# Recurrent LSTM products as three fp32r products of a split state, with a cell's input and forget terms in one operation

### What does this kernel compute?

```python
def step(carry, x_t):                      # i, f, gg, o are split from g
    h, c = carry
    g = x_t @ Wih.T + h @ Whh.T + bias
    c = sigmoid(f) * c + sigmoid(i) * tanh(gg)
    h = sigmoid(o) * tanh(c)
...
for p in range(1, 4 + 1):
    nw = 128 // p
    wins = h[:, :nw * p, :].reshape(B * nw, p, 128)
    last = lstm_last(Wih[p-1], Whh[p-1], bih[p-1], bhh[p-1], wins)
    h = h.at[:, arange(nw) * p + p - 1, :].set(last)
...
x = x + gnn0(...); x = x + gnn1(...); x = x + lstm_gcn(...); x = x + attention(...)
```

### What does the change do?

For p = 2 and p = 4 the recurrent weights are split once into a high part (fp32r) and a low one, by ScalarE or VectorE and GpSimd (U2H, U4H, U2L, U4L). After each step but the last, ScalarE copies h to an fp32r tile (rH) and VectorE forms h minus that (rL). TensorE then makes three fp32r products per gate in place of one plain one: first eight with the high part of h (rH), then four with the low part (rig, rfo). The products of p = 3 stay plain. In every cell with s > 0 the two VectorE operations (ti+1)*tg and (tf+1)*c become one over twice the columns, as ti and tf now lie side by side, and tg and c too. The constants' steps and all times of PLAN are new, so the engines' order differs in places throughout.

```diff
--- before.py
+++ after.py
+SPLIT_REC = (2, 4)
...
                 pe += [at + "xig", at + "xfo"]
             if s:
-                pe += [at + "rig", at + "rfo"]
+                pe += ([at + "rH"] if p in SPLIT_REC else []) + [at + "rig", at + "rfo"]
         act += [at + "i", at + "g"] + ([at + "f"] if s else []) + [at + "o", at + "tc"]
-        dve += ([at + "ig", at + "fc"] if s else []) + [at + "c", at + "h"]
+        if p in SPLIT_REC and not last:
+            act += [at + "rH"]
+        dve += ([at + "igfc"] if s else []) + [at + "c", at + "h"]
+        if p in SPLIT_REC and not last:
+            dve += [at + "rL"]
         if last and stage == "lstm":
...
+        "act": ["fh0", "Wg0H", "semH", "U2H", "W2H", "W1H"],
...
+            "2.1xfo": (77766, 73524, 82014, 84846), "2.1rH": (78828, 75642, 82722, 86942),
+            "2.1rig": (79772, 76586, 83666, 87886), "2.1rfo": (80008, 76822, 84610, 89047),
...
+            "4.1rH": (121730, 108465, 116816, 121250), "4.1rig": (122911, 109069, 117296, 122210),
+            "4.1rfo": (123031, 109189, 117416, 122330), "4.2xig": (127066, 110315, 118477, 123363),
...
+        WhhH, WhhL = ({p: sb(f"Whh{part}{p}", [4 * P], F32R) for p in SPLIT_REC} for part in "HL")
...
-        tc, c2 = per_chain("tc", [COLS]), flat_of(e2)
-        ig, fc = ([t[:, k * COLS // 2:(k + 1) * COLS // 2] for t in u2] for k in range(2))
-        tf, hs = ([t[:, k * COLS // 2:(k + 1) * COLS // 2] for t in flat_of(e1)] for k in range(2))
+        tc, c1 = per_chain("tc", [COLS]), flat_of(e2)
+
+        tif, tgc, igfc = ti, tg, u2
+        hs = [t[:, COLS // 2:COLS] for t in flat_of(e1)]
...
+        n2 = 2 * GB * (P // 3)
+        tif2, tgc2 = ([t[:, 0:2 * n2] for t in z_flat[k::2]] for k in range(2))
+        igfc2 = [t[:, 2 * n2:4 * n2] for t in z_flat[1::2]]
+        to2, tc2, hs2 = to[0::2], tc[0::2], flat_of(e1)[1::2]
+
+        rec_H, rec_L = ({p: [flat_phases(t, 0, 1) for t in x] for p, x in zip((2, 3, 4), tiles)}
+                        for tiles in ((x2H, x3H, x4H), (x2L, x3L, x4L)))
...
+                elif step[0] == "U":
+                    p = int(step[1])
+                    pool.wait_ge(*after_const("act" if p == 2 else "dve", step[:2] + "H"))
+                    g.tensor_tensor(WhhL[p][:, :], WhhT[:, p - 2, :], WhhH[p][:, :], ALU.subtract).then_inc(done, 1)
...
                 last = slice(s, s + (P // p - 1) * p + 1, p)
-                if what == "ig" or (what == "c" and s == 0):
+                cc = c_[:, 0:n] if p == 1 else tgc_[:, n:2 * n]
+                if what == "c" and s == 0:
                     dve.wait_ge(*after(stage, "act", c, at + "g"))
-                    v.scalar_tensor_tensor(out=(ig_ if s else cc)[:, 0:n], in0=ti_[:, 0:n], scalar=1.0,
-                                           in1=tg_[:, 0:n], op0=ALU.add, op1=ALU.mult).then_inc(done, 1)
-                elif what == "fc":
+                    v.scalar_tensor_tensor(out=cc, in0=tif_[:, 0:n], scalar=1.0, in1=tgc_[:, 0:n],
+                                           op0=ALU.add, op1=ALU.mult).then_inc(done, 1)
+                elif what == "igfc":
                     dve.wait_ge(*after(stage, "act", c, at + "f"))
-                    v.scalar_tensor_tensor(out=fc_[:, 0:n], in0=tf_[:, 0:n], scalar=1.0,
-                                           in1=cc[:, 0:n], op0=ALU.add, op1=ALU.mult).then_inc(done, 1)
+                    v.scalar_tensor_tensor(out=igfc_[:, 0:2 * n], in0=tif_[:, 0:2 * n], scalar=1.0,
+                                           in1=tgc_[:, 0:2 * n], op0=ALU.add, op1=ALU.mult).then_inc(done, 1)
                 elif what == "c":
-                    dve.wait_ge(*after(stage, "dve", c, at + "fc"))
-                    v.scalar_tensor_tensor(out=cc[:, 0:n], in0=fc_[:, 0:n], scalar=0.5,
-                                           in1=ig_[:, 0:n], op0=ALU.mult, op1=ALU.add).then_inc(done, 1)
+                    dve.wait_ge(*after(stage, "dve", c, at + "igfc"))
+                    v.scalar_tensor_tensor(out=cc, in0=igfc_[:, n:2 * n], scalar=0.5, in1=igfc_[:, 0:n],
+                                           op0=ALU.mult, op1=ALU.add).then_inc(done, 1)
...
+                if step[-2:] == "rL":
+                    full, high, low = (t[:, 0:GB * (P // 2)] for t in (hs[c], rec_H[2][c], rec_L[2][c]))
+                    dve.wait_ge(*after("lstm", "act", c, step[:3] + "rH"))
+                    v.tensor_tensor(low, full, high, ALU.subtract).then_inc(done, 1)
+                    return
...
+                if step[-2:] == "rH":
+                    act.wait_ge(*after("lstm", "dve", c, step[:3] + "h"))
+                    a(rec_H[2][c][:, 0:GB * (P // 2)], hs[c][:, 0:GB * (P // 2)], ACT.Copy).then_inc(done, 1)
+                    return
...
-                which, dst = {"i": (I, ti), "g": (G, tg), "f": (F, tf), "o": (O, to)}[what]
+                which, dst = {"i": (I, ti[c]), "g": (G, tg[c]), "f": (F, tif[c][:, n:]), "o": (O, to[c])}[what]
...
-                pe.wait_ge(*after("last", "dve", c, f"{p}.{s - 1}h"))
+                which_gates = {"rH": (I, G, F, O), "rig": (I, G), "rfo": (F, O)}[what]
+                if what == "rH":
+                    pe.wait_ge(*after_const("pool", f"U{p}L"))
+                    pe.wait_ge(*after("last", "act", c, f"{p}.{s - 1}rH"))
+                else:
+                    pe.wait_ge(*after("last", "dve", c, f"{p}.{s - 1}rL"))
                 at_0 = s % 2 * n
-                places = [(which, half_bank[which][:, at_0:at_0 + n]) for which in {"rig": (I, G), "rfo": (F, O)}[what]]
-                recurrent_products(places, WhhT[:, p - 2, :], hs[c][:, 0:n]).then_inc(done, 1)
+                places = [(which, half_bank[which][:, at_0:at_0 + n]) for which in which_gates]
+                if what == "rH":
+                    high_products(places, WhhH[p], WhhL[p], rec_H[p][c], ()).then_inc(done, 1)
+                else:
+                    low_products(places, WhhH[p], rec_L[p][c], True).then_inc(done, 1)
```

More of the change, by code:

```diff
@@ L72 @@
     "const": {
[L73 to L79, removed]
+        "pe": ["warm1", "colsum", "warm0"],
+        "act": ["fh0", "Wg0H", "semH", "U2H", "W2H", "W1H"],
+        "dve": ["warm", "fst", "fag", "half", "fve", "identr", "ebH", "out0", "in0", "colsum", "rsL", "ebL", "in1",
+                "a_in", "out1", "bgH", "a_out", "biasH", "U4H", "biasL", "W4H", "bgL", "gb", "w2", "W3H", "gbIF",
+                "gbO", "w2r", "w2b", "w1", "w1r", "maskr"],
+        "pool": ["zero", "ones", "ident", "frs", "dg", "fnb", "sem0", "sem1", "Wg0L", "semL", "U4L", "W1L", "U2L",
+                 "W4L", "W2L", "W3L"],
     },
@@ L107 @@
         "const": {
-            "warm1": (1370,), "warm0": (4279,), "colsum": (8051,),
+            "warm1": (1370,), "colsum": (6400,), "warm0": (6822,),
         },
         "front": {
[L111 to L116, removed]
+            "outb": (8650, 12438, 10226, 13960), "inb": (9318, 12906, 15284, 19648),
+            "hT": (9786, 13520, 18352, 21337), "in": (10694, 14428, 18792, 21777),
+            "gates": (11550, 15752, 20116, 22712), "out": (16640, 17496, 23600, 24456),
+            "z0": (25312, 32047, 38184, 46205), "z1": (26438, 32575, 38712, 46733),
+            "z2": (27266, 33403, 39540, 49085), "z3": (27794, 33931, 40068, 51389),
+            "sem": (29149, 35286, 41484, 52805),
         },
         "gcn": {
-            "q": (39974, 44696, 54265, 60671), "w0": (43760, 46518, 56743, 63149), "w1": (45630, 48535, 59783, 66190),
-            "w2": (55855, 50479, 62261, 68841),
+            "q": (40596, 45317, 56405, 63333), "w0": (44382, 47261, 58696, 65109), "w1": (48197, 49613, 61035, 67171),
+            "w2": (50501, 51917, 64221, 69463),
         },
         "lstm": {
[5 rows of a table removed]
[5 rows of a table added]
         },
         "pair": {
[3 rows of a table removed]
[3 rows of a table added]
         },
         "last": {
[5 rows of a table removed]
[7 rows of a table added]
         },
         "att": {
[5 rows of a table removed]
[5 rows of a table added]
         },
@@ L150 @@
         "const": {
-            "fh0": (9332,), "semH": (10245,), "Wg0H": (16974,), "W1H": (25721,), "W2H": (49128,),
+            "fh0": (7265,), "Wg0H": (15287,), "semH": (17044,), "U2H": (27559,), "W2H": (33696,), "W1H": (39833,),
         },
         "front": {
[6 rows of a table removed]
[6 rows of a table added]
         },
         "gcn": {
-            "qH": (42165, 45786, 55355, 61761), "y0": (44898, 47681, 57880, 64465),
-            "hin": (57130, 52623, 63436, 69931),
+            "qH": (42740, 46407, 57495, 64423), "y0": (47326, 48399, 60180, 66318),
+            "hin": (52510, 54558, 65311, 71100),
         },
         "lstm": {
[7 rows of a table removed]
[7 rows of a table added]
         },
         "pair": {
[4 rows of a table removed]
[4 rows of a table added]
         },
         "last": {
[10 rows of a table removed]
[11 rows of a table added]
         },
         "att": {
```

(109 more changed lines are left out.)

### Where does the old version spend its time?

The page is one execution under the profiler, slowest core; times in us unless marked ns, Lnnn a source line. Parts: engine busy times, 40 slices in busy tenths (PEclk is TensorE's granted clock), DMA queues, the critical chain, the costliest instruction groups (busy, mean ns, idle before and its releaser), DMA issues.

```text
span 157.5 us, 2879 instructions; the slowest of 8 cores (156.4 to 157.9 us)
## 1 busy us (share of the span) xinstructions
PE 146.8 (93%) x929; PEld 122.6 (78%) x929; DVE 124.0 (79%) x431; ACT 120.6 (77%) x321; POOL 30.3 (19%) x54
## 2 busy tenths in 40 slices
PE   6989989699999999999999999899999998989991
PEld 2455556598899998889899988689899998756681
DVE  2594999879957172886998698987697999898994
ACT  3068789996795829988997676845979999989980
POOL 1193155032653008300000000000000032133000
PEclk9999999999999999999999999999999999999999
DMA  3688910000000000000000000000000000000125
GB/s 79 171 195 188 305 52 6 0 0 0 0 6 0 0 0 6 0 0 0 4 0 0 0 2 0 4 0 2 0 0 4 0 0 4 0 0 2 33 77 158
DMA packets 7183, 5.12 MB, mean 32 GB/s; under 512 B 768, under 2 KB 6144, under 8 KB 7168
## 3 DMA queue, kind: packets, MB, share of 16 engines
q1 hardware_dynamic: 7168, 4.94, 11.8%
HBM read 3.89 MB, written 1.05 MB: 31 GB/s over the span
## 4 chain that ended last, share of the span: by engine, by line
PE 59%; ACT 14%; DVE 13%; DMA 5%; POOL 3%; SPq 2%; issue 2%; DVEq 0%; POOLq 0%; ACTq 0%
PE bank L1103 14%; PE bank L1089 7%; PE bank L1097 7%; PE bank L1091 7%; DMA xin<-in_x 5%; ACT h L846 4%; PE bank L1056 3%; ACT z L907 3%; PE bank L1064 2%; PE bank L1083 2%; PE bank L1078 2%; POOL rs L494 2%; PE bank L1045 2%; DVE xin L833 2%; DVE st L565 2%
## 5 line engine op out<-in xcount | busy, mean ns | idle before, releaser
L907 ACT ACTIVATE z<-bank,gb 128x128 f32<-128x128 f32 (+3 forms) x102 | 42.2, 459 | 8.2 <-PE bank L1103 5.1
L1103 PE MATMUL bank<-e,WhhT 128*128 128x128 f32 (+2 forms) x160 | 29.5, 331 | 0.1
L494 POOL TENSOR_TENSOR rs<-ve,half 128x4 f32<-128x4 f32 (+1 forms) x17 | 17.2, 1011 | 53.4 <-DVE ve L576 46.0
L1103 PEld LDWEIGHTS bank<-e,WhhT 128*128 128x128 f32 x160 | 23.3, 191 | 3.8 <-DVE e L774 0.3
L1089 PE MATMUL bank<-hH,WihH 128*128 128x256 f32 (+2 forms) x72 | 22.1, 324 | 0.2 <-ACT z L907 0.2
L846 ACT ACTIVATE h<-x,nb,rs 128x128 f32<-128x128 f32 x48 | 20.0, 486 | 2.7 <-POOL nb L498 2.7
L1091 PE MATMUL bank<-hH,WihL 128*128 128x256 f32 (+2 forms) x72 | 20.5, 299 | 0.0
L1097 PE MATMUL bank<-hL,WihH 128*128 128x256 f32 (+2 forms) x72 | 17.0, 300 | 0.0
L1089 PEld LDWEIGHTS bank<-hH,WihH 128*128 128x128 f32 x72 | 13.6, 189 | 1.1 <-ACT z L907 0.6
L1091 PEld LDWEIGHTS bank<-hH,WihL 128*128 128x128 f32 x72 | 13.6, 189 | 0.5
L846 ACT ACTIVATE h<-xin,nb,rs 128x128 f32<-128x128 f32 x16 | 6.7, 483 | 7.2 <-POOL nb L498 7.1
(11 more groups left out here) (143 smaller groups left out, 341.4 us busy)
## 6 DMA issues: line engine op xcount, KB each, us to landing
xin<-in_x SPq DMA_DIRECT2D x8, 128.0 KB, 5.8
WihT<-in_wih_t SPq DMA_DIRECT2D x1, 1024.0 KB, 11.5
out<-xin SPq DMA_DIRECT2D x8, 128.0 KB, 1.8
WhhT<-in_whh_t SPq DMA_DIRECT2D x1, 768.0 KB, 9.0
rows_bc<-in_rows SPq DMA_DIRECT2D x1, 320.0 KB, 6.3
mats<-in_sem_gcn_w SPq DMA_DIRECT2D x1, 320.0 KB, 9.6
graph_t<-in_graph SPq DMA_DIRECT2D x1, 256.0 KB, 5.2
attW<-in_att_w SPq DMA_DIRECT2D x1, 64.0 KB, 8.2
```

Of the source, the lines that this page charges most:

```text
L494: return g.tensor_tensor(rs[c][:, of], ve[c][:, 0, of], half[:, of], ALU.pow)
L907: return a(dst, src, ACT.Tanh, bias=gb[:, p - 1, which:which + 1], scale=(1.0 if which == G else 0.5) * (1.0 if p == 1 else 0.5))
L1103: ins = mm_(dst, weights[:, which * P:(which + 1) * P], x_, start=False, stop=True, skip_group_check=True)
```

### How long did it take before?

| | |
|---|---|
| median of 3 runs | 161.16 us (160.3 to 161.32) |
| profiled execution | 159.68 us, its cores' spans 156.4 to 157.9 us |
| granted TensorE clock | 0.998 to 1.000 on every core |
| PE busy | 146.8 us (93%), 929 instructions |
| PEld (weight loads) busy | 122.6 us (78%), 929 |
| DVE busy | 124.0 us (79%), 431 |
| ACT busy | 120.6 us (77%), 321 |
| POOL busy | 30.3 us (19%), 54 |

### What did the forecast say?

TensorE was taken to set the pace in the targeted stretch, with the chain of waits through its products. 161.2 + 3.9 (TensorE's net) + 1.5 (all else) = 166.6, less some falling into idle time: 166.2 us, range 162.3 to 170.5.

### Did it help?

Run time went up by 3.4%.

The changed kernel takes 165.95 us (median of 4 runs, 165.08 to 168.1); the kernel before took 161.24 us beside it (160.3 to 162.33). The ratio is 1.0335, with a 95% interval of 1.0283 to 1.0387: 3.35% slower, inside the forecast range.

The account below looks back on a forecast made before the run.

Parts of the forecast that it names:

- Layer two: 0.35 us gained per chain, 1.4 us in all: Layer two's recurrent products: twelve fp32r take about 1.41 us against 1.76 for four plain; four chains gain 1.4 us.
- Layer four: a cell 1.33 us instead of 0.89, twelve cells 5.3 us: Layer four's recurrent products of 128 columns: twelve split ones cost 0.44 us more per cell, 5.3 us over twelve cells.
- taken off 0.4: After 125 us some of TensorE's addition falls into its idle time, so 166.6 us becomes 166.2.
- The weight load probably sets the narrow products' pace: Layer four's split products: 128 columns save nothing over 256, about 0.115 us each, probably paced by one weight load per product.
- Copy and subtraction: 1.5 us with all else: Recurrent steps: sixteen ScalarE copies and VectorE subtractions, 4 us or more on two engines, partly hidden; +1.5 us, merge included.
- The merged operation gives back under 0.1 us per cell: LSTM cells: merging two cell operations was taken as a gain of under 0.1 us per cell, within the +1.5 us.
- Nothing for the reordered plan: New order of steps: counted as zero, since the forecast saw no bound moved.
- The way to the other side: Layer four's narrow products every 0.06 us, 0.72 per cell: about 159.3 us; chance of faster by over 1%: 0.07.

### Why was the prediction right, and where it was not?

The main cause of the slowdown is TensorE's work in layer four. The split makes twelve fp32r products of 128 columns out of four plain ones, and a narrow one costs nearly as much as a wide one (0.112 us against 0.118): 1.34 us per cell instead of 0.89. A plain product of 128 columns leaves two records 0.11 us apart, each with a weight load of its own, so a cell went from eight such instructions to twelve at one pace. With the copy and the subtraction left in and the plain products put back in layer four alone, the kernel took 1.0167 of the time before instead of 1.0335, and layer four's stretch (last cast for it to last residual add) fell from 30.58 to 27.07 us.

- **Layer two: 0.35 us gained per chain, 1.4 us in all.** Right by starts: twelve products of 256 columns take 1.41 us where four plain ones took 1.76. With layer four split and layer two not, the stretch that holds layer two was 82.08 us against the changed kernel's 80.73, so 1.35 us is what it gave, with its own copies and subtractions in it.
- **Layer four: a cell 1.33 us instead of 0.89, twelve cells 5.3 us.** The cost per cell was right (1.34). That all of it lands in the time was not: exchanging products alone moved the stretch by 3.5 us with the copy and subtraction present, and by 3.8 us without them (25.68 to 29.48). The other 1.5 to 1.8 us did not reach the end, where the forecast had taken off 0.4. In the first of these pairs TensorE's busy time in the stretch grew by 4.2 us and its idle time fell by 0.7. The products of only ten of the twelve cells lie in it; those of the other two, 0.9 us more by their starts, lie in the stretch ahead, which did not grow by more than 0.1 us. Why it took them up is not shown.
- **The weight load probably sets the narrow products' pace.** With 64 columns instead of 128 the starts stayed 0.111 us apart, so columns do not set it. Weight loads are 0.11 us apart as well, one to a product; that the load itself, and no other cost per product, is the limit was not separated. The Trainium skill, "TensorE: Matmul & The Clock Gate", section "LDWEIGHTS (loading the stationary operand)", has a load take its columns over 1.2 GHz, for 128 columns an estimate of 107 ns. By that rule, the trace agrees at the full clock: the loads start 0.111 us apart. At a granted clock of 0.50 they and the products of 64 columns started 0.21 us apart, twice as far; there the measurement decides. The same page's section "Back-to-back issue gap" has 81 ns per product of 128 columns in a sustained stream; the runs here measure 0.112 us for fp32r, and they decide.
- **Copy and subtraction: 1.5 us with all else.** Close for these two alone, not for all else: 1.4 us of the stretch with plain products, 1.1 us with split ones. A copy took 0.31 us where 0.26 was assumed. Whether they cost by lengthening a step, state to copy to products, or by filling ScalarE was not separated: with plain products ScalarE was busy for 22.6 of the stretch's 25.7 us without them and for 24.5 of 27.1 with them.
- **The merged operation gives back under 0.1 us per cell.** This step failed, in sign. The merged operation alone, in the old order, made the kernel 1.0078 of the time before (1.0023 to 1.0133) and longer by 0.9 us in the stretch of LSTM layers one to three and by 0.7 us in that of layer four. The forecast counted VectorE's busy time; what lies between the forget gate and the cell state grew from an operation of 284 ns to one of 421, which is the likely reason.
- **Nothing for the reordered plan.** This step failed too. The changed kernel with all recurrent products plain still took 25.68 us for layer four against 23.83: 0.7 us of it the merged operation, by the run that had it alone, and the other 1.2 us the new order, if the two add up. Which exchange of steps costs it was not tried.

Layer four's stretch in sum: 0.66 (merged operation) + 1.19 (order) + 1.39 (copy and subtraction, 27.07 - 25.68) + 3.51 (products, 30.58 - 27.07) = 6.75 us. It closes by construction, as each term is the distance between two neighbouring kernels. Ahead of it the merge cost 0.9 us and layer two's split gives about 1.3 back; the rest, down to the measured loss of 4.7 us, is gained in starts, the front of the kernel and its end, and how much of that is scatter is not shown. The forecast of 166.2 us came near the measured 165.95 partly by luck: too much for the products met nothing for the order and a gain for the merge. The products of both layers came to about 3.5 - 1.3 = 2.2 us where 3.5 were forecast, all else to about 1.4 + 1.6 + 1.2 = 4.2 us where 1.5 were, and the remaining 1.7 us, gained in starts and at the ends of the kernel, stood in no term of the forecast. The way to the other side, narrow products 0.06 us apart, was a pair's start and no rate: no unbroken run had it.

### What carries over to other kernels?

Price a split of one product into three by the distance of starts in an unbroken run of the same width and type, not by columns: here 0.12 us at 256 columns and 0.11 at 128 and at 64, against 0.44 and 0.22 for a plain fp32 product, so the split pays at 256 columns and costs at 128. Before two operations are merged, look whether one of them was made ahead of the last input: the merge then saves busy time and lengthens the wait behind that input. Two fixed instructions on one engine, the same in every variant, make a ruler that other parts' jitter does not touch; it separated terms of half a microsecond where the ratios had intervals of 0.5 to 1% to either side.

### What did the runs show that was not expected?

With fewer columns the kernel lost time through the clock. With the recurrent products of layer four cut from 128 to 64 columns, their starts stayed 0.11 us apart and TensorE stayed busy for all of 125 to 145 us on the core shown, but its granted clock, 1.00 up to 120 us, was 0.64 in 125 to 135 us and 0.50 in 135 to 145 us, and the kernel took 1.1168 of the time before (1.1062 to 1.1275), 8% more than with full columns. At the lower level a product of 256 columns went out every 0.21 us instead of 0.12. What the engine did before the fall was only this: the same instructions at the same pace with half the columns in the recurrent ones. The fall came on all eight cores between 120 and 130 us; with all 128 columns no core of the profiled execution showed one between 105 and 150 us. Whether the columns or the changed values of the states did it was not separated.
